# One gated attention and expert block: keys sorted by transfers, bfloat16 queries read out of float32 ones, and five smaller edits

**Profile.** One profiled execution on the slowest core, in us unless ns is written; L12 is line 12 of the kernel. 1 busy time (PEld: TensorE's weight loads), 2 busy tenths in 40 slices (PEclk: granted clock), 3 DMA queues, 4 the chain that ended last, 5 costly groups with the idle time before them and its releaser, 6 DMA issues.

```text
span 360.8 us, 15361 instructions
## 1 busy us (share of the span) xinstructions
PE 310.4 (86%) x5630; PEld 235.0 (65%) x5630; DVE 288.7 (80%) x1031; ACT 241.9 (67%) x604; POOL 267.6 (74%) x349
## 2 busy tenths in 40 slices
PE   3877899999998899999999967757986999999970
PEld 1525666775775676676667645545965999999960
DVE  7686989889999999999999998867677666666630
ACT  3646899998998988889889954554432555555520
POOL 6575964476787899899899887587667777777771
PEclk9969999999999999999999997895899999999995
DMA  5343545234422523332212121152124433433210
GB/s 117 96 137 120 122 120 149 88 111 104 123 78 79 161 70 105 119 99 75 89 41 73 55 76 52 50 144 77 46 89 128 141 110 111 111 102 102 62 41 0
DMA packets 47157, 34.01 MB, mean 94 GB/s; under 512 B 9800, under 2 KB 42955, under 8 KB 47083
## 3 DMA queue, kind: packets, MB, share of 16 engines
q1 hardware_dynamic: 42440, 23.90, 23.6%
q0 software_dynamic: 4352, 9.00, 7.5%
q10 hardware_dynamic: 292, 0.13, 0.2%
HBM read 17.13 MB, written 10.04 MB: 75 GB/s over the span
## 4 chain that ended last, share of the span: by engine, by line
PE 47%; POOL 17%; DVE 15%; issue 9%; ACT 6%; SPq 2%; DMA 1%; POOLq 0%; DVEq 0%; ACTq 0%
PE m L1344 11%; PE sc L1254 9%; POOL records L403 6%; POOL xn L378 4%; PE sc L1132 4%; PE pv L1207 4%; PE pv L1213 3%; DVE mx L987 3%; PE m L1306 2%; PE sc L1142 2%; PE sc L1125 2%; PE sc L1246 2%; PE m L1341 2%; PE m L1299 2%; POOL XR L389 2%
## 5 line engine op out<-in xcount | busy, mean ns | idle before, releaser
L987 DVE TENSOR_REDUCE mx<-sc 128x8 f32<-128x512 f32 x128 | 82.2, 684 | 12.8 <-PE sc L1142 12.3
L474 POOL DMA_INDIRECT out<-fo,rr x71 | 69.6, 981 | 23.1 <-issue 21.4
L403 POOL DMA_INDIRECT records<-XR,pos x64 | 63.5, 992 | 19.1 <-issue 16.2
L599 ACT ACTIVATE PT<-sc 128x512 f32<-128x512 f32 x64 | 38.1, 595 | 20.8 <-issue 14.3
L1344 PE MATMUL m<-w,fgT 128*128 x284 | 50.7, 302 | 0.1
L1254 PE MATMUL sc<-fxT,w1s 128*128 128x128 f32 x284 | 45.8, 285 | 4.7 <-DVE w1s L975 4.1
L1058 DVE SCALAR_TENSOR_TENSOR fo<-m,rr 128x128 f32<-128x128 f32 x71 | 24.8, 350 | 29.8 <-PE m L1344 29.8
L1207 PE MATMUL pv<-PT,V 128*32 128x64 f32 x2048 | 43.1, 226 | 5.2 <-DVE XR L999 4.7
L378 POOL TENSOR_SCALAR xn<-XC,mv,rstd 128x128 f32<-128x128 f32 x56 | 44.5, 803 | 0.0
L581 ACT ACTIVATE fxT<-sc 128x128 f32<-128x128 f32 x71 | 19.7, 277 | 35.4 <-PE sc L1246 35.3
L1254 PEld LDWEIGHTS sc<-fxT,w1s 128*128 128x128 f32 x284 | 38.8, 198 | 6.7 <-ACT fxT L581 4.6
(11 more groups left out here) (208 smaller groups left out, 684.9 us busy)
## 6 DMA issues: line engine op xcount, KB each, us to landing
rr<-records SPq DMA_DIRECT2D x71, 72.0 KB, 1.9
XC<-in_x SPq DMA_DIRECT2D x16, 256.0 KB, 4.3
C<-in_ctx SPq DMA_DIRECT2D x16, 256.0 KB, 3.8
Qd<-Qf SPq DMA_DIRECT2D x64, 64.0 KB, 1.9
Kd<-kb SPq DMA_DIRECT2D x64, 32.0 KB
w<-in_L_ffn_W SPq DMA_DIRECT2D x16, 128.0 KB, 3.0
out<-fo,rr POOLq DMA_INDIRECT x71, 2.3
w1l<-in_L_ffn_W SPq DMA_DIRECT2D x8, 128.0 KB, 3.9
```

The source lines that it names most:

```text
L403: nc.gpsimd.indirect_dma_start(out=records, out_offset=bass.IndirectOffsetOnAxis(ap=pos[:, u:u + 1], axis=0), in_=XR[:, u, :], in_offset=N ...
L474: nc.gpsimd.indirect_dma_start(out=out_rows, out_offset=bass.IndirectOffsetOnAxis(ap=rr[q][:, R_ID:R_ID + 1].bitcast(U32), axis=0), in_=fo ...
L599: nc.scalar.activation(pt[:, 0:2], sc[:, 0:2, 256:512], ACT.Exp)
L987: nc.vector.tensor_reduce(mx[c % 2][:, t:t + 2, HI * u:HI * u + HI], sc[:, t:t + 2, 0:256].rearrange("p t (i k) -> p t i k", i=HI), AX_X, ...
```

**Old kernel.**

- time, median of 3 (lowest to highest): 363.97 us (363.38 to 366.3)
- profiled execution, its time and its span: 362.51 us, 360.8 us
- busy: TensorE, VectorE, GpSimd, ScalarE: 310.4, 288.7, 267.6, 241.9 us
- mean granted TensorE clock (share of full): 0.953
- chain of waits: TensorE, GpSimd, VectorE, ScalarE: 47%, 17%, 15%, 6% of the span
- start of GpSimd's power for the deviation (line 355) in successive chunks, in the chain: 127.68, 140.65, 153.66, 166.61 us
- GpSimd's add on 128x4 (line 359), mean: 301 ns

**Reference program.**

```python
x = x + tanh(g_xattn) * xattn(layernorm(x), ctx, ctx)     # 16 heads of 8, softmax(q k / sqrt(8)) v, output weights
h = layernorm(x)                                          # 8192 tokens
gates = softmax((h @ w_red) @ (wg / max(norm(wg), 1e-4)).T)
e = argmax(gates)                                         # 1 of 8 experts per token
x = x + tanh(g_ffn) * max(gates) * (gelu(h @ W1[e] + b1[e]) @ W2[e] + b2[e])
```

**Change tried.**

- Keys: ScalarE writes the float32 keys once (kf), and two transfers put even and odd dimensions into the layout of the second scores (kT), which VectorE clears beforehand. The pass with the mask and its bias (bkp) goes.
- Queries: the bfloat16 copy (qb) goes; the first scores read the upper halves of the float32 queries (Qh, every second bfloat16), which now have two buffers.
- Norm: GpSimd negates the means once per chunk and adds them, where it subtracted the mean. Bias: four adds of 128, where one add of 512 read a repeated row.
- Reciprocals: they are written into a free stretch of the accumulator bank pv, and the next unit's values product waits for the division (nv_ok), not for the transposition (tv_ok).
- Logits: the four small products of a chunk are split over two slots. Waits: the second scores wait for the exponentials first.
- The expert stage's output buffers and the copies of a W1 row share one tile.

```diff
         st, mv = sb("st", [P, CU, 6]), [sb(f"mv{i}", [P, CU, 2]) for i in range(2)]
-        ve, rstd = sb("ve", [P, CU]), sb("rstd", [P, CU])
+        ve, rstd, nmean = sb("ve", [P, CU]), sb("rstd", [P, CU]), sb("nmean", [P, CU])
...
         cT, xwT = sb("cT", [P, CT]), sb("xwT", [P, P])
-        Qf = sb("Qf", [P, CT])
-        qb = [sb(f"qb{i}", [P, CT], BF16) for i in range(2)]
+        Qf = [sb(f"Qf{i}", [P, CT]) for i in range(2)]
+        Qh = [q[:, :].bitcast(BF16).rearrange("p (t h) -> p t h", h=2)[:, :, 1] for q in Qf]
         kb = sb("kb", [P, CT], BF16)
-        kT = [sb(f"kT{i}", [P, CU, 2, 2, S]) for i in range(3)]
+        kf = sb("kf", [P, CT])
+        kT = [sb(f"kT{i}", [P, 2 * CU, 2, S]) for i in range(3)]
...
         TV = sb("TV", [P, 2 * CU, 32])
-        rec = sb("rec", [P, 2 * CU, 2])
...
         rr = [sb(f"rr{i}", [P, RW]) for i in range(NB)]
-        fo = [sb(f"fo{i}", [P, D]) for i in range(NB)]
+        fo_all = sb("fo_all", [P, NB, D])
+        fo = [fo_all[:, i, :] for i in range(NB)]
+        w1l = fo_all[:, :, :].rearrange("p (e h) c -> p e (h c)", e=NE)
...
         pv = pb("pv", [P, 512])
+        rec = pv[:, 400:416].rearrange("p (a l) -> p a l", l=2)
...
         we_in, bp_out, bs_in, w1_in, w1_ok = (sem(n) for n in ("we_in", "bp_out", "bs_in", "w1_in", "w1_ok"))
-        ident_ok, const_ok, zero_v, zero_p = sem("ident_ok"), sem("const_ok"), sem("zero_v"), sem("zero_p")
+        ident_ok, const_ok, zero_v, zero_k, zero_p = (
+            sem(n) for n in ("ident_ok", "const_ok", "zero_v", "zero_k", "zero_p"))
...
                     sp.dma_start(Kd[s % 2][i::HI, i, :], kb[i::HI, :]).then_inc(kd_in[s % 2], 16)
+                sp.wait_ge(kf_ok, s + 1)
+                if s < 3:
+                    sp.wait_ge(zero_k, s + 1)
+                else:
+                    sp.wait_ge(s2_ps, CU * (s - 2))
+                for l in range(2):
+                    sp.dma_start(kT[s % 3][l::2, :, l, :], kf[l::2, :].rearrange("r (u k) -> r u k", k=S)).then_inc(kt_in[s % 3], 16)
...
                     sp.wait_ge(zero_v, (2, 4, 5)[s])
-                else:
-                    sp.wait_ge(s2_ps, CU * (s - 2))
                 for i in range(HI):
-                    sp.dma_start(Qd[s % 3][i::HI, i // 2, :], Qf[i::HI, :]).then_inc(qd_in[s % 3], 16)
+                    sp.dma_start(Qd[s % 3][i::HI, i // 2, :], Qf[s % 2][i::HI, :]).then_inc(qd_in[s % 3], 16)
...
                     nc.gpsimd.tensor_scalar(XR[:, CU * c:CU * c + CU, R_MEAN], mv[c % 2][:, :, 0], bmean[:, 1:2], None, ALU.add)
+                    nc.gpsimd.tensor_scalar(nmean[:, :], mv[c % 2][:, :, 0], -1.0, None, ALU.mult).then_inc(nmean_ok, 1)
...
-                nc.gpsimd.tensor_tensor(X[:, CU * c:CU * c + CU, :], XC[c % 3][:, :, :],
-                                        tgbo[:, :].rearrange("p (o d) -> p o d", o=1).to_broadcast([P, CU, D]),
-                                        ALU.add).then_inc(xb_ok, 1)
+                for u in range(CU):
+                    i = nc.gpsimd.tensor_tensor(X[:, CU * c + u, :], XC[c % 3][:, u, :], tgbo[:, :], ALU.add)
+                i.then_inc(xb_ok, 1)
...
+                pool.wait_ge(nmean_ok, c - 1)
...
-                    i = nc.gpsimd.tensor_scalar(xn[:, u, :], XC[c % 3][:, u, :], mv[c % 2][:, u, 0:1], rstd[:, u:u + 1],
-                                                ALU.subtract, ALU.mult)
+                    i = nc.gpsimd.tensor_scalar(xn[:, u, :], XC[c % 3][:, u, :], nmean[:, u:u + 1], rstd[:, u:u + 1],
+                                                ALU.add, ALU.mult)
...
                 act.wait_ge(b16_ok, 1)
-                act.wait_ge(par_ok, 1)
-                nc.scalar.activation(bkp[:, :], par[:, :], ACT.Copy, scale=b16[:, 1:2]).then_inc(bkp_ok, 1)
-                act.wait_ge(bkp_ok, 1)
...
-            def keys_turned(s):
-
-                if s >= 3:
-                    act.wait_ge(s2_ps, CU * (s - 2))
-                for p in range(2):
-                    i = nc.scalar.activation(kT[s % 3][:, :, :, p, :], m1[:, :].rearrange("r (u b k) -> r u b k", u=CU, b=2),
-                                             ACT.Identity, bias=bkp[:, p:p + 1], scale=par[:, p:p + 1])
-                i.then_inc(kT_ok, 1)
+            def keys_whole(s):
+
+                if s >= 1:
+                    act.wait_ge(kt_in[(s - 1) % 3], 16 * 2 * ((s - 1) // 3 + 1))
+                nc.scalar.activation(kf[:, :], m1[:, :], ACT.Identity, bias=b16[:, 1:2]).then_inc(kf_ok, 1)
...
                 if k == 0:
-                    keys_turned(0)
+                    keys_whole(0)
...
                     keys(s)
-                    keys_turned(s)
+                    keys_whole(s)
...
                         act.wait_ge(s1_ps, CU * (s - 1))
-                    nc.scalar.activation(qb[s % 2][:, :], m0[:, :], ACT.Identity, bias=b16[:, 0:1], scale=ISC).then_inc(qb_ok, 1)
-                    if s >= 1:
-                        act.wait_ge(qd_in[(s - 1) % 3], 16 * HI * ((s - 1) // 3 + 1))
-                    nc.scalar.activation(Qf[:, :], m0[:, :], ACT.Identity, bias=b16[:, 0:1], scale=ISC).then_inc(qf_ok, 1)
+                        act.wait_ge(qd_in[(s - 2) % 3], 16 * HI * ((s - 2) // 3 + 1))
+                    nc.scalar.activation(Qf[s % 2][:, :], m0[:, :], ACT.Identity, bias=b16[:, 0:1], scale=ISC).then_inc(qf_ok, 1)
...
                 nc.vector.memset(fx[i][:, D - 1:D], 1.0)
+            nc.vector.memset(kT[0][:, :, :], 0.0).then_inc(zero_k, 1)
...
             nc.vector.memset(Qd[1][:, :, :], 0.0).then_inc(zero_v, 1)
+            nc.vector.memset(kT[1][:, :, :], 0.0).then_inc(zero_k, 1)
...
                     bias_row()
+                if 3 <= k < 5:
+                    i = nc.vector.memset(kT[2][:, CU * (k - 3):CU * (k - 3) + CU, :, :], 0.0)
+                    if k == 4:
+                        i.then_inc(zero_k, 1)
...
                         m = nc.tensor.matmul(sc[:, t, 256 + P * b:256 + P * b + P].rearrange("p (i q) -> p i q", i=2),
-                                             kT[c % 3][r, u, b, :, :].rearrange("r l k -> r (l k)"),
+                                             kT[c % 3][r, 2 * u + b, :, :].rearrange("r l k -> r (l k)"),
...
                         m = nc.tensor.matmul(sc[o, t, 0:256].rearrange("p (i k) -> p i k", i=HI),
-                                             qb[c % 2][r, tokens(n, b)], Kd[c % 2][r, :, tokens(n, b)],
+                                             Qh[c % 2][r, tokens(n, b)], Kd[c % 2][r, :, tokens(n, b)],
...
                     if n % CU == 0:
-                        pe.wait_ge(qb_ok, c + 1)
+                        pe.wait_ge(qf_ok, c + 1)
...
                     c = n // CU
-                    if n % CU == 0:
-                        pe.wait_ge(md_ok, c + 1)
-                        pe.wait_ge(kT_ok, c + 1)
-                        pe.wait_ge(qd_in[c % 3], 16 * HI * (c // 3 + 1))
+                    if n:
+                        pe.wait_ge(pt_ok, n)
+                    pe.wait_ge(mx_ok, min(k - LAG1, NU))
...
                         pe.wait_ge(wc_ok, 1)
-                    else:
-                        pe.wait_ge(pt_ok, n)
-                    pe.wait_ge(mx_ok, min(k - LAG1, NU))
+                    if n % CU == 0:
+                        pe.wait_ge(md_ok, c + 1)
+                        pe.wait_ge(kt_in[c % 3], 16 * 2 * (c // 3 + 1))
+                        pe.wait_ge(qd_in[c % 3], 16 * HI * (c // 3 + 1))
...
                     if n >= 1:
-                        pe.wait_ge(tv_ok, n)
+                        pe.wait_ge(nv_ok, n)
...
-            def x_logits(c):
+            def x_logits(c, units):
...
                     pe.wait_ge(lgx_ok, c)
-                for u in range(CU):
+                for u in units:
...
                                          start=True, stop=True, skip_group_check=True)
-                i.then_inc(xw_ps, 1)
+                if CU - 1 in units:
+                    i.then_inc(xw_ps, 1)
...
                     f_rows(0)
-                if (j == 2 and 2 <= s < NC + 1) or k == CU + 3:
-                    x_logits(s - 1)
+                if j == 2 and 2 <= s < NC + 1:
+                    x_logits(s - 1, (0, 1))
+                if j == 3 and 1 <= s < NC + 1:
+                    x_logits(s - 1, (2, 3) if s >= 2 else range(CU))
...
                     pe.wait_ge(kb_ok, s + 1)
-                    pe.wait_ge(kT_ok, s + 1)
+                    pe.wait_ge(kf_ok, s + 1)
```

More of the change, by code:

```diff
@@ L97, in gated_block @@
         imask = sb("imask", [P, 2], BF16)
-        par, bkp, upar = sb("par", [P, 2]), sb("bkp", [P, 2]), sb("upar", [P, CU, 2])
+        par, upar = sb("par", [P, 2]), sb("upar", [P, CU, 2])
         mhalf = sb("mhalf", [P, CU])
@@ L107, in gated_block @@
         w2 = sb("w2", [P, NE, HH, D])
-        w1l = sb("w1l", [P, NE, HID])
         bw = sb("bw", [P, 8])
@@ L183, in gated_block @@
         chain = sem("chain")
-        st_ok, mv_ok, ve_ok, rstd_ok, xn_ok, xb_ok = (
```

(12 more changed lines are left out.)

**Forecast.** The prediction took the attention loop as bound by three nearly full engines, with the chain of waits mainly through GpSimd. It summed 364 minus 2.5 (ScalarE) plus 1 (GpSimd), other terms zero, to 362.5 us, range 358 to 367.5 us.

**Effect.** New time over old: 1.0082, so slower.

The changed kernel takes 366.09 us (median of 26 runs) where the kernel before takes 363.41 us; the ratio is 1.0082, with a 95% interval of 1.0057 to 1.0106. The change is slower by 0.8%. The profiled execution of the changed kernel took 368.3 us, 2.2 us above that median, with a span of 366.3 us; the median of the spans of 28 executions is 364.15 us. It is one of the longer executions, and what its trace shows need not be in every one.

The account below looks back on a forecast made before the run.

Parts of the forecast that it names:

- the two new transfers have eight slots of slack: zero: Transfers that sort the keys for the second scores: their result is needed eight slots later, so they cost nothing.
- ScalarE's credit of 2 to 3 us: Attention loop: one key pass (0.78 us) and the query pass (0.69 us) less per chunk; 2 to 3 us gained overall.
- GpSimd's term: Attention loop: negating means and splitting the bias add cost 0.3 to 0.8 us a chunk; half credit, about plus 1 us.
- the way out, a shorter normalization: GpSimd's four 0.80 us normalization passes a chunk might shorten if adding a negated mean is quicker than subtracting; no row showed it.
- The start on VectorE: Before the second normalization: clearing one more key buffer costs 0.91 us, ScalarE's shorter first chunk pays it back; about zero.
- The strongest way to the other side: Attention loop: GpSimd's extra 0.8 us makes it pace nearly all fourteen chunks at 13.5 us or more; time 369 us.

**Why the prediction was wrong.**

The forecast was 362.5 us, a little faster than before; the kernel is slower by 0.8% (366.09 us). The time lies in the range, on the wrong side; that it lies in it is luck, as no step of the prediction leads there the way the kernel went.

**The main cause of the outcome is the key part.** With the keys written by ScalarE again and all else of the change kept, the kernel takes 363.24 us, ratio 1.000 (0.9972 to 1.0028) to the kernel before, where the change has 1.0082 (1.0057 to 1.0106). The step of the prediction that failed is "the two new transfers have eight slots of slack: zero", that is, that the two transfers which sort the keys cost nothing because their result is needed late. The sorted keys themselves had that slack.

But the transfers stand in one queue with everything else, and they moved what comes behind them. The first expert weights were issued at 31.60 us, not 30.43 as before or 29.11 as with the keys by ScalarE. The third chunk's other key layout (Kd), which the first scores need six slots sooner, waited behind them. It landed up to 6.1 us after its issue; TensorE stood still for 3.13 us and then ran for some 6 us at a granted clock of 0.50. The Trainium skill, "DMA: Bandwidth & Descriptors", section "Queues, rings and completion order", has it that on each DMA engine descriptors are consumed in ring order. The trace agrees: Kd landed 4.7 us (median) after issue behind the weights, and 1.8 us with the weights issued a chunk later.

That the key part costs the 0.8% is shown; that it does so by this standstill is shown in part. With the same transfers and the weights one chunk later the standstill was gone, and about half the loss came back (363.64 us, ratio 1.0035, 0.9999 to 1.0071), an interval that overlaps both the changed kernel's and that without the transfers. The profiled execution was one of the longer ones (span 366.3 us, median 364.15 us), and in two other profiles with the sorting transfers and the weights ahead of Kd, TensorE came to these keys only after they had landed. Both had run longer at a granted clock of 0.50 at the start, some 10.2 us and not 3.4. How often the standstill occurs in the executions that weren't profiled is open. The key part alone, put into the kernel before, took 363.23 us where that takes 361.9 us (ratio 1.002, 0.9988 to 1.0053), which excludes the whole 0.8%. So the transfers cost this much only beside the rest of the change; what in it brings the cost out was not separated.

**A term was missing: the split of the logits products.** The prediction gave it no time. The four products use four separate groups of TensorE's columns and run side by side: four took 0.35 us and two alone 0.34 us. So the split adds 0.33 us to each chunk, on the engine that sets the pace. With the four in one slot again the kernel took 364.85 us where the kernel before takes 362.44 us (ratio 1.003, 0.9984 to 1.0076), about 0.5% less loss, and chunks that TensorE paces take 12.45 us, not 12.76. The Trainium skill, "TensorEngine Tiling (Array Packing)", section "Key Properties", says that different tiles can load weights and multiply in parallel. The trace agrees, by the same 0.35 and 0.34 us.

**ScalarE's credit of 2 to 3 us, for one key pass and one query pass less in each chunk, was mis-sized.** Its work between 100 and 150 us did fall, from 44.30 to 39.95 us. But with the second key pass put back the twelve chunks of the middle take 156.62 us against 156.75 us: this pass is worth nothing there. TensorE still waits for the exponentials as long, 3.6 us between 60 and 200 us with the second pass and 3.7 us without. The query pass was not tried by itself.

**GpSimd's term had the wrong sign.** The prediction charged 0.3 to 0.8 us a chunk for negating the means and splitting the bias add, and named the way out, a shorter normalization, without a row for it. That pass measured 440 ns, not 795: 1.42 us less in a chunk, against 0.52 us more for the four bias adds and 0.24 us for the negation, 0.66 us less in all. GpSimd left the chain of waits in the middle, where it had 18.4% in its row writes and 15.7% in the normalization alone. Whether the add or the separate tile of negated means made the pass shorter was not separated.

**The start on VectorE came out better than the forecast zero, for another reason than the one given.** The new key buffer's clearing costs its 0.91 us in the chain, which ScalarE's shorter first chunk was to pay back. But the four normalization passes behind it took 0.88 us where they took 2.89 us before: two of them had taken 2.4 us each then, and none did now. From the start of the query buffer's clearing to the end of these passes it is 2.9 us in all five profiles with the new clearing, and 3.8 us in all three without. In all eight, the first two passes end 0.08 to 0.15 us after GpSimd ends a fill of 1.8 us; so, it seems, the new clearing only took up time in which the passes stood anyway. No run moved the fill. What the key part costs, then, is not this clearing.

**The strongest way to the other side** was GpSimd pacing nearly all chunks at 13.5 us and more. It didn't happen: GpSimd stands nowhere in the changed kernel's chain of waits between 100 and 200 us. The slow side was reached through the sorting transfers and TensorE.

With the logits in one slot and the keys by ScalarE the rest of the change takes 359.82 us where the kernel before takes 361.9 us, ratio 0.9951 (0.9913 to 0.9988). The change carried a gain of about 0.5% and lost about 1.3% on two of its parts. Which of the parts left brings the gain was not separated.

**What to carry to other kernels.**

A transfer that itself has slack is not free. It takes its place in the queue of whoever issues it, so ask for every later entry of that queue when it is needed; at the start of a pipeline, where the weights are loaded, that can be soon (here TensorE stood still for 3.13 us). Products that run side by side on separate column groups took the time of one group here (0.35 us for four, 0.34 us for two): splitting them over two slots pays that time twice. A trace is one execution: before its lead or lag at the start is put down to an edit, look at the granted clock there. And load taken off an engine that others wait for gives nothing back where, as here, the waits stay as long without it.

**What the runs showed of the hardware that was not expected.**

GpSimd's pass over 128x128 with two per-partition operands took 795 ns when it subtracted the mean and 440 ns when it added the negated one from a tile of its own.

Two of VectorE's normalization passes over 128x128 at the start took 2.4 us each in the three profiles in which they stand right behind the query buffer's clearing, and 0.36 to 0.38 us in the five in which the key buffer's clearing stands between, and ended 0.08 to 0.15 us after GpSimd's fill of 1.8 us in all eight. In the three, a GpSimd operation of 1.48 us had begun before them and the fill followed it. The Trainium skill, "SBUF — State Buffer", section "SBUF: two separate sides", says that GpSimd and some of VectorE's operations share a pair of ports as an exclusive lock, which the one that starts first holds for its whole instruction. The ends of the passes fit with that, but they waited through a second GpSimd instruction, and no run here isolates it.

In the profiled execution with the logits in one slot, one small cast on VectorE took 3.54 us; it was seen in this one execution. Four more small operations on tiles of the same size follow it, and they took 0.17 to 0.18 us each. The VectorE timeline of that kernel:

```profile
37.46 3.54 DVE L807 CAST bhl<-bw 128x8 bf16<-128x8 f32 x1
41.03 0.17 DVE L808 TENSOR_TENSOR br<-bw,bhl 128x8 f32<-128x8 f32 x1
41.23 0.17 DVE L809 CAST bhl<-br 128x8 bf16<-128x8 f32 x1
41.44 0.17 DVE L810 TENSOR_TENSOR br<-br,bhl 128x8 f32<-128x8 f32 x1
```

GpSimd began four bias adds (1.71 us) at 37.47 us and went on with a row of fills and small operations to 42.1 us. Both the maximum and TensorE waited for the cast (3.08 us). The same cast took 0.37 us in the changed kernel. What made it long is open.
